# Delta mixer: the inverse applied to values and keys side by side in 64-column matmuls, the new keys turned by VectorE

## The edit

Values and negated keys, each turned, now stand in one tile `vk_t` beside each other. `apply_inverse` uses V as the stationary matrix for both and moves 64 columns, so 64 matmuls take the place of 128. Values and new keys of a chunk land next to each other in one tile over two banks. The new keys come out the other way round than before, and DVE turns them while it takes them from PSUM (`take_w` on DVE, behind `square_sums(k + 1)` and before `shift_logits(k - 1)`, once the first values have been copied); the copy on ACT is gone. The scan's matmuls are the same in number and size.

```diff
--- before.py
+++ after.py
@@ -1885,7 +1885,7 @@
             return [st.sb(f"{name}{s}", shape) for s in range(2)]
 
         xR, nkq, kT = twice("xR", [P, W2]), twice("nkq", [P, 2, W2]), twice("kT", [P, W2])
-        k_t, nkb_t, vb_t, outs = twice("k_t", [P, BL, HS]), twice("nkb_t", [P, W2]), twice("vb_t", [P, W2]), twice("outs", [P, 4, W2])
+        k_t, vk_t, outs = twice("k_t", [P, BL, HS]), twice("vk_t", [P, 2, W2]), twice("outs", [P, 4, W2])
 
         GA, N, V, Vt = st.sb("GA", [P, BL, 2, HS]), st.sb("N", [P, W2]), st.sb("V", [P, W2]), st.sb("Vt", [P, W2])
         Q, nwT, u, S = st.sb("Q", [P, W2]), st.sb("nwT", [P, W2]), st.sb("u", [P, 2, 8, HS]), st.sb("S", [P, 2, HS])
@@ -1898,7 +1898,9 @@
         rm, rr = st.sb("rm", [P, 2, BL]), st.sb("rr", [P, BL])
         lgT, sqm, oT = vbT[:].rearrange("p s t -> p (s t)"), sq, FT
 
-        X = [st.ps(f"chain_bank{b}", 512) for b in range(4)]
+        UW = st.ps("chain_banks", 1024)
+        uw = UW[:].rearrange("p (q c a d) -> p q c a d", q=2, c=8, a=2)
+        X = [UW[:, 0:512], UW[:, 512:1024]] + [st.ps(f"chain_bank{b}", 512) for b in range(2, 4)]
         Y = [st.ps(f"wide_bank{b}", 512) for b in range(4)]
 
         ch = st.chain()
@@ -2096,10 +2098,7 @@
                     pe.sem_inc(pe_step.sem, 1)
                     for b in range(BL):
                         for h in range(NH):
-                            mm(X[1][own(h), blk(b)], V[own(h), blk(b)], vb_t[s][own(h), blk(b)], start=(b == 0), stop=False)
-                    for b in range(BL):
-                        for h in range(NH):
-                            ins = mm(X[0][own(h), blk(b)], nkb_t[s][own(h), blk(b)], V[own(h), blk(b)])
+                            ins = mm(uw[own(h), b // 8, b % 8], V[own(h), blk(b)], vk_t[s][own(h), :, blk(b)], start=(b % 8 == 0), stop=False)
                     ins.then_inc(wu_ps.sem, 1)
 
                 def scan_u(n, s, c):
@@ -2110,7 +2109,7 @@
                     pe.sem_inc(pe_step.sem, 1)
                     for q in range(2):
                         for h in range(NH):
-                            ins = mm(X[1][own(h), blk(8 * q + c)], nwT[own(h), blk(8 * q + c)], S[own(h), q, :], start=False)
+                            ins = mm(uw[own(h), q, c, 0], nwT[own(h), blk(8 * q + c)], S[own(h), q, :], start=False)
                     ins.then_inc(u_ps.sem, 1)
 
                 def scan_s(n, s, c):
@@ -2293,16 +2292,12 @@
                     act.activation(sqm[:, 0], mixed[:], ACT.Square)
                     act.activation(sqm[:, 1], mw[:], ACT.Square).then_inc(sqm_ready.sem, 1)
 
-                def take_w(n):
-                    until(act, wu_ps, n)
-                    act.copy(nwT[:], X[0][:]).then_inc(w_sb.sem, 1)
-
                 def take_u(n, c):
                     if c:
                         until(act, u_ps, n, c)
                     else:
                         until(act, wu_ps, n)
-                    ins = act.copy(u[:, :, c, :], X[1][:].rearrange("p (q c d) -> p q c d", q=2, d=HS)[:, :, c, :])
+                    ins = act.copy(u[:, :, c, :], uw[:, :, c, 0])
                     ins.then_inc(u_sb.sem, 1)
 
                 def take_s(n, c):
@@ -2328,7 +2323,6 @@
                         take_hidden(k - 1)
                         take_logits(k - 1)
                     take_u(k, 0)
-                    take_w(k)
                     take_s(k, 0)
                     if route:
                         exponentials(k - 1)
@@ -2386,7 +2380,7 @@
                     c.link(vec.transpose(kT[s][:], k_t[s][:].rearrange("p b d -> p (b d)")))
                     until(vec, beta_sb, n)
                     c.link(vec.scalar_tensor_tensor(nkq[s][:, 0, :], kT[s][:], -1.0, betaB[:], ALU.mult, ALU.mult))
-                    vec.transpose(nkb_t[s][:], nkq[s][:, 0, :]).then_inc(normed.sem, 1)
+                    vec.transpose(vk_t[s][:, 1, :], nkq[s][:, 0, :]).then_inc(normed.sem, 1)
 
                 def weigh_v(n, s):
 
@@ -2395,7 +2389,7 @@
                     v = v_f[:, :, MID - 1:MID - 1 + T]
                     until(vec, lg_shifted, n - 2)
                     c.link(vec.tensor_tensor(vbT[:], v, two(betaB[:]), ALU.mult))
-                    vec.transpose(vb_t[s][:], vbT[:].rearrange("p s t -> p (s t)"))
+                    vec.transpose(vk_t[s][:, 0, :], vbT[:].rearrange("p s t -> p (s t)"))
                     for q in range(2):
                         ins = vec.transpose(outs[s][:, 3, T * q:T * q + T], v[:, q, :])
                     ins.then_inc(vb_sb.sem, 1)
@@ -2428,6 +2422,10 @@
                         vec.transpose(Vt[:], V[:]).then_inc(V_sb.sem, 1)
                     else:
                         vec.tensor_tensor(V[:], X[3][:], V[:], ALU.add).then_inc(V_sb.sem, 1)
+
+                def take_w(n):
+                    until(vec, u_sb, n, 1)
+                    vec.transpose(nwT[:].rearrange("p (b d) -> p b d", d=HS), UW[:].rearrange("p (b a d) -> p b a d", a=2, d=HS)[:, :, 1, :]).then_inc(w_sb.sem, 1)
 
                 def four(ap):
                     return ap.rearrange("p n (b d) -> p n b d", d=HS)
@@ -2541,6 +2539,7 @@
                     turn_qk(k + 1, t)
                     grow_v(k, 3)
                     square_sums(k + 1)
+                    take_w(k)
                     if route:
                         shift_logits(k - 1)
                     normalize_x(k + 2)
```

## The program it belongs to

```python
def delta_rule_chunkwise(q, k, v, beta):        # 4 heads of 32, chunks of c = 32 tokens
    q, k = l2norm(q), l2norm(k)
    v, kb = v * beta[..., None], k * beta[..., None]
    ...
    # T: inverse of a unit lower triangle of each chunk, made from kb and k
    u = jnp.einsum('bhnij,bhnjd->bhnid', T, vc)
    w = jnp.einsum('bhnij,bhnjd->bhnid', T, kbc)
    def step(S, inp):
        qi, ki, ui, wi = inp
        attn = jnp.where(mask_incl, jnp.einsum('bhid,bhjd->bhij', qi, ki), 0.0)
        u_i = ui - jnp.einsum('bhik,bhkd->bhid', wi, S)
        o_i = jnp.einsum('bhik,bhkd->bhid', qi, S) + jnp.einsum('bhij,bhjd->bhid', attn, u_i)
        S = S + jnp.einsum('bhci,bhcd->bhid', ki, u_i)
        return (S, o_i)
```

## Baseline

| what | value |
|---|---|
| median of 3 runs | 5557.9 us (5546.2 to 5559.55) |
| the profiled execution's own time | 5553.46 us |
| its span in the profile | 5551.7 us |
| PE matmul busy, share of the span | 4805.6 us, 87% |
| DVE busy | 3347.2 us, 60% |
| ACT busy | 2038.5 us, 37% |
| mean granted TensorE clock (1 is full speed) | 0.946 |
| delta mixer: first and last start of its Gram matmuls and of its last scan matmuls | 3773.4 us, 4943.3 us |
| one unit in the middle, gram at 4286.08 us to gram at 4434.32 us is two units | 74 us each |
| a stretch of one unit, 4296 to 4367 us: PE, DVE, ACT busy; granted clock | 55.80, 43.67, 17.43 us; 0.90 |

### Its profile

The page is one execution under the profiler, slowest core; times in us unless marked ns, Lnnn a source line. Parts: engine busy times, 40 slices in busy tenths (PEclk is TensorE's granted clock), DMA queues, the critical chain, the costliest instruction groups (busy, mean ns, idle before and its releaser), DMA issues. The chain is left out here.

```text
span 5551.7 us, 148110 instructions
## 1 busy us (share of the span) xinstructions
PE 4805.6 (87%) x59944; PEld 3212.1 (58%) x60008; DVE 3347.2 (60%) x6454; ACT 2038.5 (37%) x3690; POOL 510.6 (9%) x458
## 2 busy tenths in 40 slices
PE   5999959989869999999999969987887787766997
PEld 2555524446634458888888847874444444434786
DVE  4655568878868865555555554444665566665444
ACT  2444434446634434444444432221222222222222
POOL 2444400002200000000000000001111111110000
PEclk9999979999989999999999989998998999987999
DMA  2000013410034420000000000001000000000001
GB/s 78 0 0 0 0 50 81 81 33 0 0 63 76 76 61 0 0 0 0 0 0 0 0 1 0 0 0 27 17 17 20 20 20 20 20 11 1 0 0 30
DMA packets 72596, 111.33 MB, mean 20 GB/s; under 512 B 7280, under 2 KB 36176, under 8 KB 71888
## 3 DMA queue, kind: packets, MB, share of 16 engines
q1 hardware_dynamic: 71552, 105.63, 9.2%
q10 hardware_dynamic: 720, 0.67, 0.0%
HBM read 82.07 MB, written 4.72 MB: 16 GB/s over the span
## 5 line engine op out<-in xcount | busy, mean ns | idle before, releaser
L1547 DVE SCALAR_TENSOR_TENSOR large_f<-large_qk_ps,large_e 128x512 f32<-128x512 f32 x257 | 177.8, 692 | 437.5 <-ACT large_e L1507 437.5
L1394 PE MATMUL large_o_ps<-large_v,large_A 128*128 128x65 f32 x3072 | 395.6, 278 | 4.1
L1394 PEld LDWEIGHTS large_o_ps<-large_v,large_A 128*128 128x128 f32 x3072 | 362.1, 191 | 38.3 <-issue 10.8
L499 ACT ACTIVATE latent_probs<-latent_ring 128x1024 f32<-128x1024 f32 x192 | 186.1, 1021 | 222.5 <-PE latent_ring L386 222.5
L1558 DVE TENSOR_TENSOR large_A<-large_scores,large_mask 128x768 f32<-128x768 f32 x256 | 242.9, 949 | 7.3 <-PE large_scores L1394 7.3
L584 DVE TENSOR_REDUCE latent_part<-latent_ring 128x8 f32<-128x1024 f32 x132 | 154.9, 1215 | 149.0 <-PE latent_ring L362 149.0
L2016 PE MATMUL delta_wide_bank<-delta_xT,delta_wtap 128*128 128x512 f32 x408 | 214.2, 656 | 30.2 <-DVE delta_outs L2406 19.5
L1394 PE MATMUL large_scores<-large_f 64*128 64x256 f32 (+1 forms) x2048 | 238.2, 349 | 0.0
L1505 ACT ACTIVATE large_neg<-large_qk_ps 128x512 f32<-128x512 f32 x257 | 153.4, 597 | 217.6 <-PE large_qk_ps L1394 217.6
L1394 PEld LDWEIGHTS large_scores<-large_f 64*128 64x128 f32 x2048 | 181.3, 186 | 86.1 <-issue 74.3
L1516 ACT COPY large_yT<-large_yT_ps 128x256 f32<-128x256 f32 x256 | 95.3, 372 | 357.1 <-PE large_yT_ps L1455 357.1
(11 more groups left out here) (501 smaller groups left out, 11120.1 us busy)
## 6 DMA issues: line engine op xcount, KB each, us to landing
ffn_b_gB<-ffn_b_route SPq DMA_DIRECT2D x16, 2048.0 KB, 15.4
ffn_d_gB<-ffn_d_route SPq DMA_DIRECT2D x16, 2048.0 KB, 15.8
delta_prod<-delta_v_f SPq DMA_DIRECT2D x272, 70.0 KB
weights_in_turn<-F_w_dram SPq DMA_DIRECT2D x2, 2048.0 KB, 11.0
out_dram<-x SPq DMA_DIRECT2D x1, 4096.0 KB, 15.9
consts<-const_dram ACTq DMA_DIRECT2D x1, 514.5 KB, 3.6
weights_in_turn<-B_w1T_dram SPq DMA_DIRECT2D x1, 512.0 KB, 3.8
weights_in_turn<-B_w3T_dram SPq DMA_DIRECT2D x1, 512.0 KB, 4.6
```

The lines of the kernel that those rows point to most:

```text
L499: act.activation(probs[u][:, 8 * p:8 * p + 8, :], pair(T_SLOT[u][p]), ACT.Exp, scale=SCALE).then_inc(expd.sem, 1)
L1394: return pe.matmul(out, lhsT, rhs, start=start, stop=stop, **k)
L1547: vec.scalar_tensor_tensor(f[:, p % 2, :], QK[:], 0.0, e[:, p % 2, :], ALU.max, ALU.add).then_inc(f_ready.sem, 1)
```

## Timing with the edit

Change in run time: -1.0%.

| what | before | after |
|---|---|---|
| median of 4 runs | 5553.61 us (5546.2 to 5559.55) | 5499.43 us (5494.24 to 5502.55) |
| ratio after to before, 95% interval | | 0.9897 (0.9877 to 0.9916) |
| span of the profiled execution | 5551.7 us | 5492.5 us |
| delta mixer, first Gram matmul to the last scan matmuls | 1169.9 us | 1111.0 us (3770.1 to 4881.1 us) |
| one unit, mean of 14 | 74.22 us | 70.74 us |

The kernel became faster by 54 us by the medians, 1.03% by the ratio. The whole difference of the two spans, 59 us, lies in the mixer, and 47 us of it in one stretch of each unit, the application of the inverse: from its first matmul to the first copy by ACT it took 5.2 us a unit before and 2.2 us after (82.8 and 35.6 us divided by 16).

A forecast was written before the change was run, and what follows sets the result against it. A chain through PE in the delta mixer was taken to set the pace; savings of 0.45, 0.25 and 0.5 us made 1.2 us a unit, 19 us over 16 units: 5538 us, with part of the better case 5536 us, between 5510 and 5562.

The forecast's parts named there:

- the chain inverse, first values, state, exponentials, second chunk's values: Delta mixer, units of about 73 us: no engine is full, this chain through PE sets the pace, and the change touches it.
- The merged matmuls: Applying the inverse on PE: one group of 128 with 64 columns replaces two groups of 128, saving 0.45 us a unit.
- the hole's price: PE's "issue" hole in the second group: 128 of about 1,950 matmuls go, in proportion saving 0.5 us a unit.
- better case: The 2.27 us hole in the second group vanishes for good, worth over 2 us; part of it gives 5536 us.
- the sum: All savings in the delta mixer together: 1.2 us a unit, 19 us over 16 units, giving 5538 us.
- The move of the keys from ACT to DVE: End of the inverse to second chunk's values: 3.1 us becomes about 2.85 us, saving 0.25 us a unit.
- The way to a slower kernel: Holes only move into the scan, logits delay the exponentials: 1 us a unit lost, 5574 us; slower by over 0.3%: 0.09.

## Afterwards

### Why the prediction was wrong, and where it was right

The main cause of the measured 54 us is that PE no longer runs out of code while it applies the inverse. Before, 256 small matmuls stood back to back in each of the 16 units; each group of 128 took about 1.3 us at the full granted clock, and ahead of the last 9 or 28 of them (in 14 of the 16 units) PE stood still, 35.0 us in 16 units, with nothing to wait for that the profile names. After, with 128 matmuls of 64 columns, not one such hole is left there, and 17 fewer packets of 16.4 KB come over the instruction queue. With the matmuls split again into 256, and all else of the change kept, the kernel took 5549.14 us, that is the time before; with 192 it took 5539.44 us. With all code of the loop 8 KB later the hole of the kernel before moved by 64 matmuls but stayed, and the time was 5551.73 us. The number of dense instructions at this place is thus shown as the cause.

That the hole is the wait for a packet is borne out by the traces, though no edit changed when a packet comes. All 69 holes of over 1 us in the mixer before ended 1.2 to 1.9 us after a packet of the instruction queue had landed, and they stand 256 instructions apart, which is one packet. The 512 instructions of the old application held two such places, 1.1 us of work apart at the full granted clock, and the hole came at the second; the 256 of the new one hold one. The first cost nothing in 13 of 14 units before and in all units after.

The Trainium skill ("Runtime: NRT & Kernel Launch", section "Instruction fetch mechanics") says that each engine's instructions come through a memory refilled in blocks of 16 KiB, 256 instructions. Trace and runs agree: 16.4 KB a packet, 17 packets fewer for 256 fewer instructions in each of 16 units. The Trainium skill says in the same section that the cost of crossing a block is mostly hidden. Here that held for the first crossing in the application and not for the second, which cost 2.2 us a unit.

Point by point:

- That the chain inverse, first values, state, exponentials, second chunk's values sets the pace was right: what the application lost, the unit lost (2.9 us of 3.5 us a unit).
- The merged matmuls were to save 0.45 us a unit, from 2.3 to 1.85 us. The sign was right and the size a little small. Of the 47.2 us that the application's stretch lost in 16 units, 35.0 us are the keys' holes and 1.5 us the values', and 10.7 us the rest, 0.67 us a unit.
- The step that failed is the hole's price. The hole of 2.27 us was named and its cause guessed rightly, as instructions that arrive late in dense runs, but then it was put in at 0.5 us a unit, in proportion to the matmuls that go, with "over 2 us" only as a better case. Measured: 2.2 us a unit, 35.0 us in all. A hole is not spread over the code; it stands at a fixed place. The earlier trace rows show it in this group, and the groups by form of the kernel before give 35.0 us ahead of the keys' matmuls alone. With that number in place of 16 x 0.5 us, the sum would have been 16 x (0.45 + 0.25) + 35.0 = 46 us in place of 19 us.
- The move of the keys from ACT to DVE was to save 0.25 us a unit between the end of the application and the second chunk's values. The stretch from the first to the second chunk's values did become shorter, by 0.35 us a unit (46.9 to 41.2 us in 16 units), but not for that reason, and that the size is near is luck. With only the copy moved to VectorE the kernel took 5551.54 us (ratio 1.0001). A unit at the full granted clock and without a hole there takes 2.43 us from the one copy to the other in both kernels: the 0.59 us copy only filled time, and the table load of 1.28 us and the exponentials behind it are the same. The difference is the clock: behind the hole the granted clock was 0.50 to 0.75 in 9 of 16 units before, and the eight wide matmuls ahead of the second chunk's took 1.85 us in place of 1.06 us in the unit looked at; after the change it was 1.00 there in 15 units. The prediction has no term for this.
- The way to a slower kernel was not taken. The logits' shift ends behind the turned keys, but still about 0.2 us before the table load does, and the exponentials end 2.52 us after the first values' copy starts (2.56 us before, mean of 15 units). The holes did not all move into the scan: of 148.6 us that end in a matmul, 120.3 us are left, though 36.5 us left the application.

Left open is what the place of the loop's code is worth. With it 8 KB later the changed kernel had 102.8 us of holes in place of 120.3 us and a ratio of 0.9879 in place of 0.9897, with overlapping intervals; the kernel before had about 150 us of holes either way and a ratio of 0.9995. Of the 261 packets that landed during the mixer before, 69 were followed by a hole of over 1 us. In the application it was the second in the dense run that cost; which ones cost in the scan and elsewhere was not worked out.

### What to carry to other kernels

Where a run of small matmuls is dense, count its instructions and not only its columns: by the pace alone (8.6 ns for each of 256 matmuls of 32 columns, 14.0 ns for each of 128 of 64) the merge is worth 0.4 us a unit, and the application became 2.9 us shorter. A hole called "issue" at the same count before the end of the same group, unit after unit, is a fixed loss of that group; price it whole, from the group's own idle time, and see whether it recurs every 256 instructions. Ask also what lies dense around it, since a mere reordering can move it: with the wide matmuls put between the groups the kernel took 5547.54 us, as before. And look at the granted clock behind the hole. Work moved between engines beside a longer load on the same chain, here the 1.28 us table load, gave nothing that shows.

### What the runs showed of the hardware

- At the full granted clock the small matmuls of 32 columns followed one another at 8.6 ns, weight loads included, those of 64 columns at 14.0 ns. In the first unit, at 0.50 before and 0.55 after the change, it was 13.6 and 27.4 ns.
- PE's holes called "issue" stand 256 of its instructions apart, and each one of over 1 us ended 1.2 to 1.9 us after a packet of 16,384 bytes had landed from the instruction queue (69 before, 56 after).
- The holes follow the place of the code: 64 matmuls put ahead of the loop moved the hole of the kernel before by 64 matmuls within its group, from 9 to 73 before the end.
- Behind a hole of about 2 us the granted clock often fell: before the change it was 0.50 to 0.75 between the first and the second chunk's values in 9 of 16 units.
- Turning a whole 128x512 tile while taking it from two PSUM banks in strides of 64 columns took DVE 0.717 us on average, against 0.711 us for one from SBUF.
